# Attention and expert layer on eight cores: a fourth tile beside each quarter of the first weights, and three transfers moved in the opening of the K and V stage

## The diff under test

Four edits in the opening of the K and V stage:

- the fourth plain tile of group 0 goes with the other three at each quarter; its product lies in the bank of `pKV`, and so the first KV product waits until all four tiles are evicted;
- x chunk 1 is asked for when the casts of two quarters are done, not three; the second weights still follow it directly in the same queue;
- the bf16 store of chunk 0 waits until the second weights have landed;
- the seven setup loads are issued behind the two weight loads of the first quarter, not ahead of them.

```diff
@@ po_kv
-            for g in range(3):
+            for g in range(2):
                 e.wait_ge(s_kc[g], 5 if g else 4)
             load_x(1)
@@ sp_first
             for g in range(4):
+                if g == 1:
+                    sp_setup(e)
                 if g > 0:
                     e.dma_start(xst[:, 4 * g - 4:4 * g, :],
@@ sp_kv
                     e.wait_ge(s_x0[0], 16)
                     for g in range(1, 4):
                         e.wait_ge(s_kc[g], 5)
+                    for g in range(4):
+                        e.wait_ge(s_wp[g], 32)
@@ pe_kv
-                dst = pP[:, PSLOT[tau], :]
+                dst = pP[:, PSLOT[tau], :] if t != 3 else pKV[:]
@@ pe_kv, segment
+                        if w == w0:
+                            e.wait_ge(s_kev, 4 * g + 1)
                         if w >= 2:
                             e.wait_ge(s_xm, w - 1)
                         product(1, pF[w % 2], x_quarter(w, 0, 0),
@@ pe_kv
                 e.wait_ge(s_kc[g], 5 if g else 4)
-                for t in range(3):
+                for t in range(4):
                     plain(t, 4 * g, 4 * g + 4)
-            e.wait_ge(s_kev, 2)
-            e.wait_ge(s_vev, 2)
-            plain(3, 0, NCH)
             segment(0, 2)
@@ kv_product
-                n = 2 * PLAIN.index(u) + 2
+                n = max(2 * PLAIN.index(u) + 2, 4)
@@ ac_kv, plain_k
                 relu(ktm[:, u % 3, t % 2, :],
-                     pP[:, PSLOT[t % 4], 0:512], s_kev)
+                     pP[:, PSLOT[t % 4], 0:512] if t != 3
+                     else pKV[:, 0:512], s_kev)
@@ ve_kv, plain_v
-                              pP[:, PSLOT[t % 4], 512:1024]
+                              pP[:, PSLOT[t % 4], 512:1024] if t != 3
+                              else pKV[:, 512:1024]
@@ block.sync
-            sp_setup(e)
             sp_first(e)
```

## What the kernel has to compute

```python
# per core: x is [4096, 2048] f32; 16 heads of 128
Q = relu(x @ wq.T) / SCALE;  K = relu(x @ wk.T) / SCALE
V = x @ wv.T;                U = silu(x @ wu.T)
KV = einsum('bhld,bhle->bhde', K, V)          # per head, summed over all 4096 rows
O  = einsum('bhld,bhde->bhle', Q, KV)
x  = layernorm(x + (srms_norm(O) * U) @ wo.T)
x  = layernorm(x + ffn(x))   # 16 experts mixed into one causal attention head of 128
```

## Where the time went without the edit

| what | value |
|---|---|
| median of 3 runs | 4046.63 us (4039.33 to 4737.83) |
| profiled execution, its own time | 4048.39 us |
| span of its slowest core (core 2) | 4045.6 us; the others 4029.3 to 4043.1 us |
| mean granted TensorE clock by core | 0.985 to 0.988 |
| TensorE busy | 3875.4 us, 96% of the span |
| VectorE, ScalarE, GpSimd busy | 66%, 49%, 20% |
| TensorE busy in 0:20, 20:40, 40:60, 60:80 us | 3.60, 13.03, 9.97, 15.05 us |
| TensorE busy in 80:100, 100:120, 120:140, 140:160 us | 19.89, 18.14, 18.28, 19.89 us |
| DMA share in the same eight stretches | 0.80, 0.99, 1.07, 1.08, 1.08, 0.18, 0.07, 0.90 |
| setup constants landed, first setup matmul | 12.5 us, 13.08 us |

### Profiler output for the unedited kernel

The page is one execution under the profiler, slowest core; times in us unless marked ns, Lnnn a source line. Parts: engine busy times, 40 slices in busy tenths (PEclk is TensorE's granted clock), DMA queues, the critical chain, the costliest instruction groups (busy, mean ns, idle before and its releaser), DMA issues.

```text
span 4045.6 us, 69337 instructions; the slowest of 8 cores (4029.3 to 4045.6 us)
## 1 busy us (share of the span) xinstructions
PE 3875.4 (96%) x22061; PEld 2120.1 (52%) x22454; DVE 2687.9 (66%) x3573; ACT 1975.1 (49%) x3659; POOL 809.7 (20%) x623
## 2 busy tenths in 40 slices
PE   6999999999999999999999899999999999799988
PEld 2444444458888888844444344444444444344443
DVE  3344655547777776635655688978896989477774
ACT  2222222236777766722222277777777777132431
POOL 1000201300000000000000443334333433233223
PEclk8999999999999999999999999999999999899999
DMA  9466754344443525576757735353535343567775
GB/s 221 89 141 146 142 171 98 96 124 110 122 128 108 142 102 130 141 174 202 207 179 218 165 84 126 92 128 84 126 93 125 84 114 116 124 169 193 180 172 179
DMA packets 515363, 560.53 MB, mean 139 GB/s; under 512 B 152643, under 2 KB 425668, under 8 KB 505028
## 3 DMA queue, kind: packets, MB, share of 16 engines
q1 hardware_dynamic: 390388, 364.69, 30.7%
q0 software_dynamic: 109648, 128.47, 19.0%
q10 hardware_dynamic: 14976, 62.92, 4.4%
HBM read 474.23 MB, written 125.83 MB: 148 GB/s over the span
## 4 chain that ended last, share of the span: by engine, by line
PE 86%; DMA 5%; DVE 4%; issue 3%; ACT 1%; POOL 1%; SPq 1%; DVEq 0%; ACTq 0%; POOLq 0%
PE pW L1637 10%; PE pO L2436 9%; PE pXa L1958 7%; PE pXb L1958 7%; PE pQY L1031 6%; PE pFa L637 5%; PE pFb L637 5%; PE pQXb L1031 4%; PE pQXa L1031 4%; PE pQXc L1031 4%; PE pYa L1958 4%; PE pZ L1958 3%; PE pYb L1958 3%; PE pQZ L1031 3%; PE pGa L637 2%
## 5 line engine op out<-in xcount | busy, mean ns | idle before, releaser
L2436 PE MATMUL pO<-waoT,opr 128*128 128x512 bf16 x1995 | 474.5, 385 | 37.1 <-DMA waoT<-wao 16.6
L2035 ACT ACTIVATE wst<-pXa,wrt 128x128 bf16<-128x128 f32 x564 | 373.2, 1034 | 173.4 <-PE pXa L1958 173.4
L1637 PE MATMUL pW<-ou,wop 128*128 128x512 bf16 x1996 | 446.7, 379 | 3.1 <-issue 0.5
L2035 ACT ACTIVATE wst<-pXb,wrt 128x128 bf16<-128x128 f32 x552 | 365.6, 1034 | 135.1 <-PE pXb L1958 135.1
L1468 POOL TENSOR_TENSOR ysum<-ybf 128x1024 bf16<-128x1024 bf16 x93 | 201.8, 2170 | 677.4 <-PE pXa L1958 348.0
L2436 PEld LDWEIGHTS pO<-waoT,opr 128*128 128x128 bf16 x2048 | 196.9, 99 | 265.7 <-issue 57.4
L1637 PEld LDWEIGHTS pW<-ou,wop 128*128 128x128 bf16 x2048 | 197.1, 98 | 260.8 <-issue 30.0
L1662 ACT ACTIVATE asq<-abuf 128x512 bf16<-128x512 f32 x128 | 80.5, 629 | 371.8 <-DVE abuf L1736 366.1
L1463 POOL TENSOR_TENSOR ysum<-ybf 128x1024 bf16<-128x1024 bf16 x93 | 215.2, 2314 | 35.4 <-DMA ybf<-ybf_s 25.4
L2088 DVE TENSOR_REDUCE accf<-wst 128x128 f32<-128x2048 bf16 x96 | 193.9, 2019 | 27.1 <-DVE wst L2082 27.1
L2343 POOL TENSOR_TENSOR psum_q<-psum_q,asq 128x512 f32<-128x512 f32 x112 | 135.1, 1206 | 340.9 <-ACT asq L2591 336.0
(11 more groups left out here) (316 smaller groups left out, 8188.0 us busy)
## 6 DMA issues: line engine op xcount, KB each, us to landing
ybf<-ybf_s SPq DMA_DIRECT2D x96, 1024.0 KB, 6.3
xb<-xbf_s SPq DMA_DIRECT2D x46, 2048.0 KB, 8.1
xs<-x_fm SPq DMA_DIRECT2D x128, 256.0 KB, 5.8
y_s<-abuf SPq DMA_DIRECT2D x56, 512.0 KB, 9.3
a<-y_s POOLq DMA_DIRECT2D x48, 512.0 KB, 4.7
z_fm<-a ACTq DMA_DIRECT2D x48, 512.0 KB, 3.8
xbf_s<-xb SPq DMA_DIRECT2D x8, 2048.0 KB, 7.7
opst<-oprojh ACTq DMA_DIRECT2D x16, 1024.0 KB, 7.9
```

The lines of the kernel that those rows point to most:

```text
L1637: mm = e.matmul(pW[:, n % 4, :], wop[:, k // 2, j, k % 2 * 128:k % 2 * 128 + 128], ou[c % 2][:, j, :], start=(j == 0), stop=(j == NCH - 1))
L2035: op = e.activation(dst[:, :, s0 + i], by_expert(src[:])[:, :, i], AF.Copy, scale=wrt[:, g, c + i:c + i + 1])
L2436: mm = e.matmul(pO2[:, n % 2, :], opr(ei)[:, k * 128:(k + 1) * 128], waoT(c)[:, ei, :], start=(ei == 0), stop=(ei == E - 1))
```

## A guess before measuring

Full DMA engines bound the opening, and TensorE sets the pace behind it. The product needing the weight sums starts 3 us earlier, up to 7 if quarters are not delayed: 4046.6 - 4 = 4043 us, range 4031 to 4054.

## Timing with the edit

The kernel needs nearly the same time, 0.24% more.

The kernel became slower: 4054.42 us median of 11 runs against 4046.63 us, ratio 1.0024 with a 95% interval of 1.0014 to 1.0035, which is some 10 us (6 to 14). That is within 2%, but in the opposite direction to the forecast, and just above the top of its range (4054 us). The profiled execution after took 4049.57 us, its slowest core 4046.1 us, hardly more than the 4045.6 us of the one before. The slowest core of a single run scatters by several us (4048.3 to 4055.8 us in seven of the runs after), so the cause is not to be read from two spans; it is read from fixed marks in the opening.

What follows compares the result with a forecast made beforehand.

Steps and rivals of the forecast that it cites:

- the opening to be bound by the DMA engines: First 110 us of 4046: DMA engines full from about 8 to 100 us, TensorE waiting for weights, then 4.9 us for chunk 1.
- a shift there to reach the end unchanged: Behind the first 110 us TensorE sets the pace, so a shift of the opening should reach the end unchanged.
- the chunk landing at 65 to 71 us: x chunk 1, landing at 77.5 us before, should land at 65 to 71 with the store away and an earlier request.
- the store to be in the way of the chunk: Opening, DMA queues: the 2 MB store of chunk 0, ahead of x chunk 1, costs about 7 us of all DMA engines.
- VectorE's sums and evictions: Behind the last cast: VectorE's chain ends some 17 us later; the product needing it starts near 79 us, not 81.8.
- the quarters, sharing the engines with the chunk: Third and fourth quarter of weights: last cast about 4 us later, near 62 us and not 58.1.
- the chunk costs about 15 us of all engines: Opening, DMA queues: x chunk 1, 2 MB written, costs about 15 us of all DMA engines.
- 32 matmuls behind the last cast, not 56: TensorE behind the last cast: 32 matmuls take about 9.5 us, so it has its tiles near 71.5 us.
- the later setup: Setup loads behind the first quarter: in the shadow of the second quarter, costing nothing to 1 us.
- The forecast's own way to the slower side: Opening: chunk and second weights take half the engines from the last two quarters; last cast 10 us late, product at 85, 4050 us.

## Review

### Why the prediction was wrong

The main cause of the 10 us: asking for x chunk 1 behind two quarters of weights instead of three put the chunk in front of the quarters that TensorE needs first. With that edit alone undone the last cast started at 55.9 us and not at 69.3, the first plain product of group 1 at 104.2 us and not at 116.0, and the kernel took 4031.3 us on the first four cores, 3.7 us less than the kernel before (4035.0 us) on the same cores. The other way round, with only the setup loads put back and the early request kept, it took 4044.4 us, 9.4 us more than before. In that kernel the first plain product of group 1 came 9.4 us later than before, so the loss of the opening reached the end there. With the setup loads ahead in both, and both on the same chip, the early request alone moved the last cast from 54.8 to 68.7 us, that plain product from 102.4 to 115.4 us, and the time from 4032.9 +- 4.3 to 4044.4 +- 2.0 us.

The four edits can be priced at that plain product by single profiles, each mean over eight cores, in one order of adding them. Cores scatter by some 2 us, so the two smallest steps are no more than likely. The first and the last row come from one chip and the three between from another; a kernel that should match the one before up to the first product with weight sums (the fourth tile alone moved) did so on that other chip, with 53.7 us for the last cast and 80.9 us for that product, against 53.8 and 80.6:

| kernel | last cast, us | first plain product of group 1, us | step |
|---|---|---|---|
| before | 53.8 | 106.1 | |
| store of chunk 0 behind the second weights | 53.7 | 100.1 | -6.0 |
| and the fourth tile beside each quarter | 54.8 | 102.4 | +2.4 |
| and the setup loads behind the first quarter | 55.9 | 104.2 | +1.7 |
| and chunk 1 asked for behind two quarters | 69.3 | 116.0 | +11.8 |

**What held.** The forecast took the opening to be bound by the DMA engines and a shift there to reach the end unchanged: the two profiled executions are 9.9 us apart from the plain product at 116 us on to 324 us, and the timed runs 9.7 us (6 to 14). That the two numbers are so near is partly luck, as waits for later chunks of x, which scatter by several us, left 5.7 us of the shift at 873 us in that pair. The forecast had the chunk landing at 65 to 71 us: its last part landed at 69.8 us in the mean over the cores. It took the store to be in the way of the chunk, at about 7 us: with the store alone moved, the product on chunk 1 started 4.9 us earlier (71.7 us, from 76.6) and the plain product 6.0 us earlier. And it took VectorE's sums and evictions to end some 17 us behind the last cast: measured are 18.8 us (69.3 to 88.1 us).

**The step that failed.** The forecast said that the quarters, sharing the engines with the chunk, would come about 4 us later, the last cast near 62 us. They came 15.5 us later in all, at 69.3 us, and 13.4 us of that is the early request (55.9 to 69.3 us). The forecast had itself worked out that the chunk costs about 15 us of all engines, and then charged the quarters with a quarter of it. Two queues that are both full took about equal shares here. The DMA queues of core 0 after the change, in 40:46, in 46:52 and in 58:64 us (packets, MB, share of 16 engines):

```profile
q1 hardware_dynamic: 515, 1.02, 55.8%
q0 software_dynamic: 425, 0.43, 51.6%
...
q1 hardware_dynamic: 479, 0.95, 53.1%
q0 software_dynamic: 480, 0.47, 52.9%
...
q0 software_dynamic: 814, 0.81, 90.0%
q1 hardware_dynamic: 184, 0.36, 22.2%
```

With its half of the engines the SP queue (q1) can't bring the third and fourth quarter before the chunk is in as well. How long the four loads of the chunk took on this core (their issue by GpSimd with its first and last start, and their time to landing):

```profile
L503 POOL DMA_DIRECT2D xb<-x_fm x4: 750/759/770, 36.3 to 38.5; - x4
...
DMA to landing us min/median/max: 13.6/21.6/33.0
```

The last load of the chunk was asked for at 38.5 us and landed 33.0 us later, at 71.5 us; the last cast started at 72.84 us. So the chunk and the last quarter were in almost together, in the mean over the cores at 69.8 and 69.3 us. The Trainium skill, on the page "DMA: Bandwidth & Descriptors", section "Queues, rings and completion order", says that each DMA engine goes round-robin between the queues that have work for it, a packet at a time; the 479 and 480 packets in 46:52 agree. The stretch 58:64 is not equal: there the last of the first weights and of the chunk trickled in beside the second weights, which GpSimd's queue (q0) sends right behind the chunk. Holding the second weights back until the last cast brought that cast from 69.3 to 66.7 us, so they cost 2.6 of the 13.4 us and the chunk itself 10.8, most of its about 15. In that kernel the mean load of the 16 engines fell from 9 tenths to 2 over 6 us before the last bytes were in, and again the chunk (65.0 us) and the last quarter (cast at 65.25 us) ended together on core 0. Why some engines had run empty while others still had work stays open.

**What that made of the gain.** The forecast counted on 32 matmuls behind the last cast, not 56. That is so, but it pays only where the last cast ends last. In the kernel before the chunk did, by 4.9 us on core 2, and with the fourth tile alone the product on chunk 1 started at 76.8 us against 76.6, while TensorE waited 8.5 to 15.2 us for it. In the changed kernel the last cast does end last, but only because it had been made 15.5 us late; the chunk, for whose sake that was done, had landed 13 us before the product that uses it (71.5 and 84.7 us on core 0; 69.8 and 80.8 us in the mean). Asked for 10 us earlier than in the kernel before (34.2 and 44.2 us), it landed less than 2 us earlier than with the later store alone (69.8 and 71.5 us), as it now had to share the engines with two quarters. Whether the fourth tile repays anything in that kernel was not tried.

**Setup.** The forecast gave the later setup 0 to 1 us. The first setup matmul went from 13.8 to 19.3 us; put back alone it was worth 0.6 us beside the early request, 1.7 us without it. Both are within the scatter of single profiles. The timeline of the SP queue on core 0 after the change shows why it need not be free:

```profile
2.68 1.39 SPq L332 DMA_DIRECT2D simn<-sim  x1
4.11 9.01 SPq L332 DMA_DIRECT2D sigG<-gates  x1
...
16.73 0.43 SPq L581 DMA_DIRECT2D xst<-x_fm  x1
```

The small load behind `simn` stood 9.01 us in the queue (8.3 to 10.3 us on the eight cores), so the second quarter was asked for at 16.73 us, where the kernel before asked for its second quarter at 6.5 to 10.8 us. From 14 to 19 us the engines ran low, which the busy share of the 16 engines in 0:20 us of the same core tells (40 slices):

```profile
DMA  0000064998995999999999999999767632210386
```

The forecast's own way to the slower side was the main cause found here: chunk and second weights take half of the engines from the last two quarters, with the last cast 10 us late and 4050 us. Measured are 15.5 us and 4054.4 us. So the mechanism was named, but left out of the sum, and its size was put too low.

### What to carry to other kernels

A transfer asked for earlier in another queue took half of the engines here from the moment it was asked for. Where the engines are full, charge most of its time to whatever was in flight (here 10.8 of about 15 us), and ask whether that is needed first. Ask for the thing that is needed last behind the thing that is needed first, and move what nobody waits for, like the store of chunk 0, behind both. Before shortening the work behind one arrival, read which arrival ends last: where TensorE already waited 4.9 us for another one, 24 matmuls fewer gave nothing.

### What the runs showed of the hardware

- Work taken out ahead of a wait can come back as a slower clock. With 2.19 us of idle time ahead of them eight 128x512 products took 1.89 us, with 6.76 us ahead of them 3.57 us (core 1, the kernels with the store moved, without and with the fourth tile beside the quarters). The granted clock was 1.00 and 0.50 in these stretches, 2.4 and 1.2 GHz, and from one matmul to the next it was 0.22 and 0.42 us. The Trainium skill, "TensorE: Matmul & The Clock Gate", section "Wait — 56ns, not 53.3ns?", gives 215.7 and 426.7 ns for this size, and the trace agrees within 2%.
- A byte written cost about twice as much in GpSimd's queue, which casts f32 to bf16 on the way: 8.91 MB took 38.9% of the engines in 170 us, where 18.03 MB in the SP queue took 35.3% (core 2 before). Counted by the f32 bytes that it reads, twice those written, GpSimd's queue is at 2.2% per MB and the SP queue at 2.0%.
- An issue can stand in the SP queue for long. Behind two weight loads of 1 MB each and `simn`, a load of 128 KB in runs of 64 bytes, the next issue took 8.3 to 10.3 us on the eight cores; behind `simn` without the weight loads, in the kernel before, the same issue took 0.9 to 1.3 us. So `simn` alone doesn't do it; what the two together fill up is not shown.
- Two full queues ended together: the chunk and the last quarter of weights landed within 2 us of each other on every core, though the chunk had been asked for 10 us earlier than before.
- Two profiled executions of kernels that differ by 9.7 us showed spans of 4045.6 and 4046.1 us. Marks in the changed stage, averaged over eight cores, gave 9.9 us; that this is within 0.2 us of the timed difference is partly luck, as its interval is 6 to 14 us.
